# Earlier residual rows, two widenings on ScalarE, and six unused products in every second unit's step

## The edit

Three parts. The four residual pieces of the first expert group are issued after the transposes of units 230, 235, 240 and 245, the wait for all query loads moving ahead of the first; the other twelve stay behind the last transpose. The widenings of units 253 and 255 go from GpSimd to ScalarE, behind its last exponential. In every odd unit's step of the loop, behind the product with the values, TensorE does six products of 128x256 in bf16 into the unused half of that product's bank, which nobody reads.

```diff
+    def residual_in(self, sp, n):
+        g, t = n // E, n % E
+        if n < AWAY:
+            src = self.x_kept[P * n:P * n + P, :].rearrange("(a e) d -> a e d", e=E)
+        else:
+            src = self.keep["x_all"][:, n, :]
+        sp.dma_start(self.xe[P // E * t:P // E * t + P // E, E * g:E * g + E, :], src
+                     ).then_inc(self.xe_first if g == 0 else self.xe_rest, 16)
     def sync(self, sp):
-        for g in range(EG):
-            for t in range(E):
...
+        for n in range(E, T):
+            self.residual_in(sp, n)
...
+        XE_UNITS = (230, 235, 240, 245)
+        ON_SCALAR = (UNITS - 3, UNITS - 1)
+        WARM = 6
...
-            for slot in range(2):
-                sp.wait_ge(q_in[slot], 48 * T // 2)
+                if unit == XE_UNITS[0]:
+                    for slot in range(2):
+                        sp.wait_ge(q_in[slot], 48 * T // 2)
+                if unit in XE_UNITS:
+                    experts.residual_in(sp, XE_UNITS.index(unit))
...
-                    pe.wait_ge(widened, v.unit() + 1)
+                    if v.peeled and v.unit() in ON_SCALAR:
+                        pe.wait_ge(widened_a, ON_SCALAR.index(v.unit()) + 1)
+                    elif v.peeled and v.unit() > ON_SCALAR[0]:
+                        pe.wait_ge(widened, v.unit())
+                    else:
+                        pe.wait_ge(widened, v.unit() + 1)
...
                     last.then_inc(pv_mm, 1)
+                    if at.exists() and not at.first() and not at.even():
+                        for n in range(WARM):
+                            pe.matmul(bank(O_BANK + v.slot())[:, D:2 * D], keep["identb"][:, :],
+                                      keep["kT"][:, n, 0:D], start=True, stop=True)
...
+            for unit in ON_SCALAR:
+                v = At(unit // BODY, unit % BODY, True)
+                wait_turned(act, v)
+                act.wait_ge(pv_mm, unit - NV + 1)
+                act.copy(pT[:, v.k % NV, :, :].rearrange("p (w j) q -> p w j q", j=2),
+                         words[:, v.k % NW, :].bitcast(U8).rearrange("p (w q j) -> p w j q", w=8, j=2)
+                         ).then_inc(widened_a, 1)
...
-                if v.exists():
+                if v.exists() and not (v.peeled and v.unit() in ON_SCALAR):
                     wait_turned(pool, v)
```

More of the change, by code:

```diff
@@ L1269, in two @@
         return self.both(b).rearrange("p (e d) -> p e d", e=E)
-    def sync(self, sp):
-        for g in range(EG):
-            for t in range(E):
[L1277 to L1283, removed]
+    def residual_in(self, sp, n):
[6 more added lines that the diff above has]
+                     ).then_inc(self.xe_first if g == 0 else self.xe_rest, 16)
+    def sync(self, sp):
+        for n in range(E, T):
+            self.residual_in(sp, n)
         for g in range(EG):
@@ L1527, in attention_and_experts @@
             sem, ("sa_mm", "sb_mm", "max_a", "max_b", "bias_made", "exp_made"))
-        widened, pv_mm = map(sem, ("widened", "pv_mm"))
+        widened, widened_a, pv_mm = map(sem, ("widened", "widened_a", "pv_mm"))
         turned = [sem(f"turned{n}") for n in range(NW)]
```

## The program it belongs to

```python
q = _fq_sym(q, axis=-1)                       # integers times a scale
k = _fq_sym(k, axis=-1)
v = _fq_sym(v, axis=2)
attn = jnp.einsum('bhqd,bhkd->bhqk', q, k)    # 1 x 16 heads x 2048 x 2048
attn = jax.nn.softmax(attn.astype(jnp.float32), axis=-1)
attn = _fq_unsigned(attn, axis=-1)            # 0..255
out = jnp.einsum('bhqk,bhkd->bhqd', attn, v)
x = x + out @ Wp + bp                         # the residual rows are x
...
x4 = x.reshape(B, G, E, H)                    # row n goes to expert n % 4
gate, up = jnp.split(jnp.einsum('bgeh,ehd->bged', x4, gate_up_proj), 2, axis=-1)
x = x + jnp.einsum('bgei,eih->bgeh', silu(gate) * up, down_proj).reshape(B, N, H)
```

## Where the time went without the edit

| | |
|---|---|
| time, median of 3 | 1011.33 us (1006.74 to 1013.18) |
| the profiled execution | 1014.55 us, span 1012.8 us |
| busy share | VectorE 85%, TensorE 74%, ScalarE 71%, GpSimd 64% |
| 500 to 900 us, VectorE busy | 97.29, 97.42, 97.16, 48.12 and 48.80 us of 100, 100, 100, 50 and 50 |
| same, ScalarE busy | 90.81, 90.99, 90.71, 45.11 and 45.52 us |
| granted clock there, share of full | 0.85, 0.83, 0.84, 0.81 and 0.82 |
| whole-unit copies (L1981) | first at 381.5 us, last at 921.9 us, 112 of them |

### Profiler output for the unedited kernel

The page is one execution under the profiler, slowest core; times in us unless marked ns, Lnnn a source line. Parts: engine busy times, 40 slices in busy tenths (PEclk is TensorE's granted clock), DMA queues, the critical chain, the costliest instruction groups (busy, mean ns, idle before and its releaser), DMA issues.

```text
span 1012.8 us, 22038 instructions
## 1 busy us (share of the span) xinstructions
PE 748.4 (74%) x7485; PEld 488.1 (48%) x7573; DVE 864.9 (85%) x1412; ACT 722.5 (71%) x780; POOL 651.3 (64%) x637
## 2 busy tenths in 40 slices
PE   6888898887665766676666767667767767768898
PEld 5667777776422333333333333333333333335797
DVE  2768888889898898899999999999999999996433
ACT  3365555553667857898899898999898998996220
POOL 3322233333145768789899898899898988898200
PEclk9799999998777777778788787888798887786799
DMA  8111444421434759776566566566565565656401
GB/s 275 48 27 38 89 84 88 87 53 33 84 63 73 135 90 202 144 122 120 104 125 118 108 121 119 106 125 122 107 124 112 112 119 112 116 111 127 55 41 42
DMA packets 358535, 103.37 MB, mean 102 GB/s; under 512 B 345670, under 2 KB 356188, under 8 KB 358492
## 3 DMA queue, kind: packets, MB, share of 16 engines
q1 hardware_dynamic: 358288, 102.81, 50.9%
q10 hardware_dynamic: 204, 0.02, 0.0%
HBM read 13.39 MB, written 3.15 MB: 16 GB/s over the span
## 4 chain that ended last, share of the span: by engine, by line
issue 30%; DVE 18%; PE 16%; DMA 3%; ACT 2%; DVEq 1%; SPq 1%; POOL 1%; POOLq 0%; ACTq 0%
PE ps L1687 10%; DVE s_score L1961 7%; DVE s_score L1969 5%; DVE s_score L1981 3%; DMA v1T<-s_prob 3%; PE ps L1344 2%; PE ps L1303 1%; ACT s_prob L2060 1%; PE ps L1354 1%; SPq L1642 1%; PE ps L1797 1%; PE ps L1328 1%; DVE qT L1430 0%; DVE qT L1444 0%; DMA late<-late 0%
## 5 line engine op out<-in xcount | busy, mean ns | idle before, releaser
L2060 ACT ACTIVATE s_prob<-s_score,s_bias,sq_tile 128x2048 uint8<-128x2048 f32 x256 | 535.9, 2093 | 88.8 <-POOL s_bias L2107 76.2
L2116 POOL TENSOR_SCALAR s_pT<-v1T 128x2048 bf16<-128x2048 uint8 x256 | 486.8, 1902 | 39.9 <-issue 8.9
L1687 PE MATMUL ps<-kT,v1T 128*128 128x512 bf16 x943 | 344.8, 479 | 197.4 <-DVE s_score L1981 124.7
L1981 DVE TENSOR_SCALAR_CACHE_REDUCE s_score<-ps 128x2048 f32<-128x2048 f32 x112 | 256.3, 2289 | 14.5 <-PE ps L1687 12.4
L1687 PEld LDWEIGHTS ps<-kT,v1T 128*128 128x128 bf16 x1024 | 80.7, 107 | 313.0 <-DVE s_score L1981 125.6
L1797 PEld LDWEIGHTS ps<-x_all,s_pT 128*128 128x128 bf16 x4096 | 151.8, 101 | 99.8 <-issue 59.0
L1969 DVE TENSOR_SCALAR_CACHE_REDUCE s_score<-ps,s_smax 128x1024 f32<-128x1024 f32 x144 | 184.1, 1279 | 3.0 <-PE ps L1687 2.6
L1961 DVE TENSOR_SCALAR_CACHE_REDUCE s_score<-ps 128x1024 f32<-128x1024 f32 x144 | 175.8, 1221 | 8.6 <-ACT s_prob L2060 5.2
L1797 PE MATMUL ps<-x_all,s_pT 128*128 128x16 bf16 x4096 | 147.1, 172 | 5.2 <-POOL s_pT L2116 5.1
L2107 POOL TENSOR_SCALAR s_bias<-s_smax,sq_tile 128x1 f32<-128x1 f32 x256 | 68.5, 268 | 64.1 <-issue 27.7
L1181 POOL TENSOR_SCALAR f_k<-f_k 128x512 bf16<-128x512 f32 x8 | 5.0, 621 | 78.0 <-DVE f_k L1058 78.0
(11 more groups left out here) (206 smaller groups left out, 946.1 us busy)
## 6 DMA issues: line engine op xcount, KB each, us to landing
v1T<-qT SPq DMA_DIRECT2D x32, 128.0 KB, 2.8
v1T<-s_prob SPq DMA_TRANSPOSE x256, 3.1
ctx<-in_ctx SPq DMA_DIRECT2D x8, 256.0 KB, 3.3
qT<-in_L_ffn_w SPq DMA_DIRECT2D x2, 1024.0 KB, 6.9
late<-in_L_ffn_gate_up_proj SPq DMA_DIRECT2D x4, 512.0 KB, 5.3
out<-qT SPq DMA_DIRECT2D x4, 512.0 KB, 2.6
x_all<-in_x SPq DMA_DIRECT2D x1, 1792.0 KB, 12.0
x_kept<-x_all SPq DMA_DIRECT2D x4, 256.0 KB, 2.5
```

What stands on the lines that cost most here:

```text
L1687: last = pe.matmul(bank(home + n - blocks[0]), q_tile[:, at.slot(), at.head() // 2, at.head() % 2, :], keep["kT"][:, at.head() // 2, 512 * ...
L1981: dve.tensor_scalar(score[:, n, :], four(whole_home(at)), 1.0, None, ALU.mult, ALU.max, accum_out=smax[:, n, 1:2]).then_inc(max_b, 1)
L2060: act.activation(prob[:, at.k % NP, :], score[:, n, :], ACT.Exp, bias=bias[:, n:n + 1], scale=sq_tile[:, at.slot(), 0, at.head():at.head() ...
L2116: pool.tensor_scalar(pT[:, v.k % NV, :, :].rearrange("p (w j) q -> p w j q", j=2), words[:, v.k % NW, :].bitcast(U8).rearrange("p (w q j) ...
```

## On the chip

Run time went down by 1.5%.

The changed kernel takes 996.31 us (median, 992.24 to 997.16) against 1012.25 us (1006.74 to 1013.91) for the kernel before in the same measurement. The ratio is 0.9848 with a 95% interval of 0.9811 to 0.9885, so about 16 us less. The profiled execution has a span of 990.5 us. The granted clock, averaged over a whole execution, was 0.941 to 0.953 in the four of the changed kernel and 0.839 to 0.867 in the executions of the kernel before.

A forecast was written before the change was run, and what follows sets the result against it. VectorE was taken to bound the kernel from 382 to 926 us. From 1011.3 us, 9.5 for the clock and 2.9 for the end of attention (2.4 and 0.5) were subtracted, giving about 999 us, range 991 to 1012 us.

The forecast's parts named there:

- VectorE bounds attention, and waits only where TensorE is at 1.2 GHz: From 382 to 926 us VectorE is busy 97.42 us of 100; at clock 0.50 it waits 0.47 us a period.
- The products fit into TensorE's pause and stop most of the clock's falls: In attention, six products fit the 1.22 us TensorE waits for VectorE; pauses more than halved, most clock falls go.
- the 0.7 us of the forecast: Predicted cost of the six products in a period at the high clock level; about 1.3 us at the low one.
- The reason given, shorter pauses: In attention the clock fell after stretches where TensorE paused; pauses more than halved were expected to end most falls.
- What the clock gives back is four fifths of 12.4 us, 8 to 10 us net: VectorE's waits before whole copies sum to 12.4 us; four fifths return, less what remaining low periods pay.
- The strongest other way, falls as often as before and 1.3 us more in each low period, 1053 us: In attention, about 35 low periods gain 1.3 us each: 45 us more, less 3; slower by over 1% had chance 0.13.
- The early residual rows take 2.4 us from the chain of the end: At attention's end the addition no longer waits for residual rows after the projection's last products: 2.4 us less.
- The two widenings on ScalarE keep GpSimd from taking it back: At attention's end, two widenings on ScalarE, idle by then, keep GpSimd from taking back the 2.4 us.
- Half a microsecond more from a higher clock in the projection's last products: At the end of attention, a higher clock in the projection's last products was estimated to save 0.5 us more.

## Looking back

### Why the prediction was right, and which terms were off

The main cause: the six unused products kept TensorE's granted clock at 1.00 through attention, where it had averaged 0.83, so that VectorE, which bounds that stretch, no longer waits for late scores. With these products alone added to the kernel before, it took 996.12 us against 1010.37 us, a ratio of 0.9898 (0.9846 to 0.9949), and in its trace the attention loop, from the first whole-unit score copy to the end of the last score copy, took 526.9 us, against 527.9 us in the changed kernel and 544.0 us before. The changed kernel without them took 1006.96 us, a ratio of 0.9988 (0.9954 to 1.0021).

- *VectorE bounds attention, and waits only where TensorE is at 1.2 GHz.* Right. In the trace before, 32 of the 111 distances between starts of whole-unit copies end in a listed wait, and the granted clock over each of these averages 0.79 or less; none of those at 1.00 ends in one. With the change the waits for TensorE's scores went from 12.4 us in 30 waits to 0.5 us in one, at an unchanged 2.29 us a copy. The one left is before the first such copy, at 376.99 us, where the clock is still 0.50.
- *The products fit into TensorE's pause and stop most of the clock's falls.* Right as far as the result goes: the pause before the next scores went from 1.22 to 0.55 us, and from 500 to 900 us the clock was 1.00 throughout. Six of the products took 0.82 us at 2.4 GHz, a little more than the 0.7 us of the forecast (from its own rows, 1.04 us for four of twice the width, comes 0.78 us). The reason given, shorter pauses, was too simple. With products of 16 columns in place of 256 the mean pause before the next scores also shrank, from 1.13 to 0.93 us, and the clock stayed at 0.81 and the time at 1008.61 us, a ratio of 0.9987. These runs don't separate the columns from the length of the pause that is left.
- *What the clock gives back is four fifths of 12.4 us, 8 to 10 us net.* This term was mis-sized. The loop became 544.0 - 527.9 = 16.1 us shorter. All of the falls went, not four fifths; and the listed wait of 0.47 us was less than the price of a low period. Two whole copies start 921.93 - 916.80 = 5.13 us apart at the low level and 4.56 us apart at the high one, so a full low period costs 0.57 us; 30 of them make an estimate of 17.1 us. Summed over the trace, the 32 distances that end in a wait are 5.08 us on average and 16.7 us longer than as many of 4.56 us. The listed wait is the smaller number mainly because it starts behind the 0.08 us read of the accumulator, which runs beside the next copy where nothing waits.
- *The strongest other way, falls as often as before and 1.3 us more in each low period, 1053 us.* It didn't occur: with the products there were no low periods left from 500 to 900 us. What the products cost at 1.2 GHz over many periods therefore wasn't measured.
- *The early residual rows take 2.4 us from the chain of the end.* Nearly right. From the last score copy's end to the addition it was 937.22 - 925.44 = 11.8 us before and 914.47 - 904.84 = 9.6 us after, 2.2 us less.
- *The two widenings on ScalarE keep GpSimd from taking it back.* Right: with all of them on GpSimd the inverse deviation began 14.5 us after the last score copy, not 13.3 us, and its normalisation 15.6 us after, not 14.4 us.
- *Half a microsecond more from a higher clock in the projection's last products.* Mis-sized: these eight took 2.22 us, 2.43 before, 0.2 us less. The eight ahead of them took 3.64 us, 3.77 before, with the clock at 0.50 from 905 to 910 us. The low clock there is no fixed result of the products: with the six products alone the clock stayed at 1.00 until 915 us and the first eight took 2.21 us, but the addition waited for the late residual rows all the same, 12.1 us after the last score copy. With early rows and moved widenings but no products, the clock was 0.66 from 920 to 925 us and 1.00 from 925 to 930 us, and the addition came 8.8 us after the last score copy, not 9.6 us. So a higher clock there may be worth about 0.8 us, an estimate from two single executions, and the six products in the loop don't secure it. The whole stretch behind the last score copy became 87.4 - 85.7 = 1.7 us shorter, not 2.9 us.

The forecast change was 9.5 + 2.9 = 12.4 us, the measured one 15.9 us by the medians. In the traces the loop gave 6.6 us more than forecast and the end 1.2 us less, so the second error hid a part of the first. That the forecast of 999 us came near 996.31 us is in part luck of that kind. The profiled executions add up to 16.1 + 1.7 = 17.8 us for the changed parts, more than the medians; the one before, at 1014.55 us, is among the slower of its kernel, and the changed one, at 992.24 us, is the fastest of its four. The part ahead of the loop, which the change doesn't touch, varied by 6 us among the profiled executions (first whole copy at 375.2 to 381.5 us), so a single span is a poor measure here.

The Trainium skill, "TensorE: Matmul & The Clock Gate", section "What's actually happening", says that the gate sets TensorE's clock by how busy it has lately been; this trace agrees, with 0.83 without and 1.00 with the extra products. Its section "A second HAM failure mode: psum-queue depth-cycling" tells of small pauses between groups of products that make the clock swing between its two levels; the trace agrees: before the change TensorE waited 1.22 us for VectorE in a period at 2.4 GHz, and of the 2.5 us pieces from 660 to 670 us the first had 0.50 and the third and fourth 1.00.

### What to carry to other kernels

Where the bounding engine waits for TensorE only in stretches at 1.2 GHz, products that nobody reads can pay, if they fit into a pause that TensorE has at 2.4 GHz and write where nobody reads: here 672 of them made the loop 16.1 us shorter. Price a low stretch by the distance between starts of the bounding engine's instruction at the two levels (5.13 and 4.56 us), not by its listed waits. Judge such products by the granted clock they bring and not by their number: six of 16 columns brought nothing. When a transfer is taken off a chain, look at once for the engine that is the next to end; here GpSimd would have kept 1.2 us up to the first normalisation, and 0.4 us at the kernel's end, in one execution each.

### What was not expected of the hardware

- The clock had no low piece at all from 500 to 900 us with six products of 256 columns in each period, and averaged 0.81 with six of 16 columns, no better than with none (0.84 without, 0.83 in the kernel before).
- Behind the loop the clock differs between executions. In the changed kernel, whose last score copy ends at 904.84 us, it fell at once; the windows, in the columns used above, show how it went on:

```profile
905.00:910.00 5.00, 4.47 (x29) 3.98 (x30) 3.16 (x3) 3.92 (x4) 4.83 (x4) 0.50 0.56 108
910.00:915.00 5.00, 5.00 (x76) 4.41 (x75) 0.53 (x1) 1.90 (x1) 3.13 (x3) 0.88 0.85 175
915.00:920.00 5.00, 2.55 (x46) 2.06 (x42) 3.82 (x14) 3.27 (x3) 3.07 (x3) 0.81 1.07 163
920.00:925.00 5.00, 3.58 (x15) 3.21 (x16) 1.20 (x3) 2.46 (x3) 0.00 (x0) 0.50 0.70 85
925.00:930.00 5.00, 5.00 (x30) 5.00 (x29) 0.00 (x0) 0.42 (x1) 0.00 (x0) 0.67 0.00 0
```

TensorE is busy for 4.47 us of 5 in the first of them and is still at 1.2 GHz. It rises, falls again after the 2.55 us of work from 915 to 920 us, and rises once more in the last. With the six products alone added, the last score copy ends at 902.14 us and the clock stays up for another 13 us, with TensorE busy for little more than half of the last piece:

```profile
900.00:905.00 5.00, 3.12 (x47) 2.46 (x45) 4.18 (x7) 4.70 (x5) 4.65 (x5) 1.00 0.55 105
905.00:910.00 5.00, 3.68 (x45) 3.46 (x45) 1.63 (x1) 1.32 (x2) 5.00 (x3) 1.00 0.69 123
910.00:915.00 5.00, 2.57 (x53) 2.17 (x52) 0.72 (x1) 0.00 (x0) 5.00 (x4) 1.00 1.03 234
```

What decides between the two isn't shown by these runs.
